# Copying the first expert's weights of each chunk by DMA inside SBUF instead of on VectorE

**Profiler page.** The page is one execution under the profiler, slowest core; times in us unless marked ns, Lnnn a source line. Parts: engine busy times, 40 slices in busy tenths (PEclk is TensorE's granted clock), DMA queues, the critical chain, the costliest instruction groups (busy, mean ns, idle before and its releaser), DMA issues.

```text
span 470.1 us, 12980 instructions
## 1 busy us (share of the span) xinstructions
PE 442.9 (94%) x3750; PEld 419.4 (89%) x3750; DVE 374.8 (80%) x1541; ACT 360.6 (77%) x981; POOL 296.9 (63%) x303
## 2 busy tenths in 40 slices
PE   3999999999999989989999999999999999999992
PEld 3878888888888778888999999999999999999992
DVE  3699999999999978989977777777776776786761
ACT  3878778788877778866777878878878788788771
POOL 0664777777777675357777777565556565565563
PEclk9999999999999999999999999999999999999998
DMA  7954676667545341222232222222222222122100
GB/s 221 319 138 137 208 219 209 189 198 215 157 143 159 95 125 42 60 77 78 86 95 84 88 77 82 73 78 71 64 77 86 56 83 74 56 81 66 47 35 0
DMA packets 66902, 52.22 MB, mean 111 GB/s; under 512 B 10681, under 2 KB 62531, under 8 KB 66833
## 3 DMA queue, kind: packets, MB, share of 16 engines
q1 hardware_dynamic: 56736, 34.19, 26.1%
q0 software_dynamic: 9088, 17.07, 10.2%
q10 hardware_dynamic: 1008, 0.14, 0.2%
HBM read 30.53 MB, written 22.66 MB: 113 GB/s over the span
## 4 chain that ended last, share of the span: by engine, by line
PE 61%; DVE 30%; issue 4%; ACT 1%; DMA 1%; DVEq 1%; POOL 1%; POOLq 0%; ACTq 0%
PE bank L1313 26%; PE bank L1299 17%; DVE row L710 7%; PE bank L1294 5%; DVE pr L680 3%; PE bank L1275 3%; PE bank L1217 3%; DVE st L687 3%; DVE st L718 3%; PE bank L1198 2%; DVE onehot L854 1%; PE bank L1253 1%; DVE row L725 1%; PE bank L1242 1%; PE bank L1250 1%
## 5 line engine op out<-in xcount | busy, mean ns | idle before, releaser
L491 POOL DMA_INDIRECT out_rows<-x_adj,out_ids x156 | 155.4, 996 | 89.0 <-DVE x_adj L1041 49.0
L586 ACT ACTIVATE gT<-bank,wbuf 128x256 f32<-128x256 f32 (+1 forms) x368 | 132.2, 442 | 54.5 <-PE bank L1299 38.7
L482 POOL DMA_INDIRECT rows_by_group<-row,pos x128 | 126.0, 984 | 63.2 <-issue 39.6
L1313 PE MATMUL bank<-wbuf,gT 128*128 128x128 f32 x1248 | 154.3, 275 | 0.4 <-ACT gT L586 0.4
L1313 PEld LDWEIGHTS bank<-wbuf,gT 128*128 128x128 f32 x1248 | 146.8, 192 | 0.9 <-ACT gT L586 0.6
L1299 PE MATMUL bank<-xsT,w1buf 128*128 128x256 f32 x768 | 106.0, 286 | 0.5 <-issue 0.5
L1299 PEld LDWEIGHTS bank<-xsT,w1buf 128*128 128x128 f32 x768 | 94.6, 188 | 1.0 <-issue 0.7
L1032 DVE TENSOR_TENSOR xsT<-bank,xsT 128x256 fp32r<-128x256 f32 x64 | 27.0, 422 | 42.2 <-ACT xsT L575 41.8
L521 ACT ACTIVATE gz<-x_adj,bias,rstd 128x128 f32<-128x128 f32 x128 | 52.4, 481 | 0.6 <-DVE bias L700 0.6
L1041 DVE TENSOR_TENSOR x_adj<-bank,xb 128x256 f32<-128x256 f32 (+1 forms) x92 | 35.2, 382 | 18.6 <-issue 14.5
L988 DVE TENSOR_SCALAR xs<-rows 128x128 f32<-128x128 f32 x156 | 48.5, 354 | 0.3 <-issue 0.3
(11 more groups left out here) (147 smaller groups left out, 652.4 us busy)
## 6 DMA issues: line engine op xcount, KB each, us to landing
rows<-rows_by_group SPq DMA_DIRECT2D x64, 132.0 KB
x_adj<-in_x SPq DMA_DIRECT2D x32, 256.0 KB, 3.8
x_adj<-in_adj SPq DMA_DIRECT2D x32, 256.0 KB, 3.8
rows_by_group<-pad_rows SPq DMA_DIRECT2D x14, 264.0 KB
out_rows<-x_adj,out_ids POOLq DMA_INDIRECT x156, 2.3
rows_by_group<-row,pos POOLq DMA_INDIRECT x128, 2.6
rows<-rows_by_group SPq DMA_DIRECT2D x28, 66.0 KB
experts<-in_L_ffn_W SPq DMA_DIRECT2D x1, 1024.0 KB, 6.1
```

The lines of the kernel that those rows point to most:

```text
L482: pool.indirect_dma_start(rows_dram, bass.IndirectOffsetOnAxis(ap=pos[:, pair % 4, g:g + 1], axis=0), row[:, r, b, E:E + ROW], None).then_ ...
L491: pool.indirect_dma_start(out, bass.IndirectOffsetOnAxis(ap=out_ids[:, c % IDBUFS, j:j + 1], axis=0), ob[:, m, j], None, bounds_check=TOKE ...
L586: last = act.activation(gT[:, t, s, h, 0:size], ps_h[t][s][:, h, 0:size], ACT.Gelu, bias=wbuf[:, m, s, PACK - HT + h:PACK - HT + h + 1])
L1313: last = pe.matmul(ps_y[t][:, j], gT[:, t, s, h, j * P:(j + 1) * P], wbuf[:, m, s, HID + h * P:HID + (h + 1) * P], start=s + h == 0, stop= ...
```

**Starting point.**

| what | value |
|---|---|
| time, median of 3 executions (range) | 472.23 us (472.15 to 472.24) |
| time of the profiled execution | 472.05 us |
| its span | 470.1 us |
| busy: TensorE, VectorE, ScalarE, GpSimd | 442.9, 374.8, 360.6, 296.9 us |
| 140 to 180 us: TensorE, VectorE busy | 36.57, 36.90 us |
| 180 to 225 us: TensorE, VectorE busy | 41.44, 40.13 us |
| 260 to 300 us: TensorE, VectorE busy | 40.00, 31.31 us |
| DMA engines' mean busy share, 225 to 460 us | 0.17 to 0.31 |
| 256 KB load of `x` in the first stage, from issue to landing, median | 3.8 us |
| queue of SyncE, 225 to 460 us | 8.39 MB in 14.0% of the time of 16 DMA engines |
| granted TensorE clock, mean | 0.995 |

**Computes.**

```python
def _L0_gnn_ref(x, adj, ...):
    h = layer_norm(x, ln_gamma, ln_beta)
    agg = einsum('bij,bjh->bih', adj, h)
    conv = einsum('bkh,ho->bko', agg, W_rel) + b_rel + einsum('bkh,ho->bko', h, W_root)
    return x + relu(conv)

def _L0_ffn_ref(x, Wg, bg, W1, b1, W2, b2):       # E = 8, D = 128, H = 256, K = 2
    gate_scores = x @ Wg + bg
    _, idx = top_k(gate_scores, K)
    mask = one_hot(idx, E).sum(axis=-2)
    h = gelu(einsum('td,edh->teh', xf, W1) + b1[None])
    y = einsum('teh,ehd->ted', h, W2) + b2[None]
    return einsum('ted,te->td', y, mf)

x = x + _L0_gnn_ref(_layernorm(x), adj, ...)
x = x + _L0_ffn_ref(_layernorm(x), ...)
```

**Patch.** The first expert's weights of every chunk are copied from one place of SBUF to another by two DMAs on SyncE's queue (for a narrow chunk, by one). SyncE reads the number of the expert from the chunk table, waits for `down(c - 4)`, and starts the transfers in front of the loading of the rows of chunk c + 4. VectorE's `first_weights` is gone, and so are ScalarE's copies of the first weights of chunks 0 and 1. TensorE and ScalarE wait for the transfers by one semaphore for each buffer.

```diff
+def first_weights_in(c):
+    return 16 * sum(tiles(i) for i in range(c % BUFS, c + 1, BUFS))
...
-        w1buf = sb("w1buf", [P, BUFS, 2, 2, HID], F32R)
+        w1buf = sb("w1buf", [P, BUFS, 2, 2, HID])
...
+            def weights(c):                                   # SyncE
+                m, skip = c % BUFS, LEFT_OUT[tiles(c)]
+                if c >= BUFS:
+                    sp.wait_ge(s_y, c + 1 - BUFS)
+                (e,) = values(mybir.EngineType.SP, c, slice(1, 2, 1), E - 1)
+                if tiles(c) == CJ:
+                    sp.dma_start(w1buf[:, m, 0].rearrange("p w c -> p (w c)"),
+                                 w1_hl[:, bass.ds(e, 1)].rearrange("p o w c -> p (o w c)").bitcast(F32))\
+                        .then_inc(s_w[m], 16)
+                sp.dma_start(wbuf[:, m, 0, skip:PACK],
+                             experts[:, bass.ds(e, 1), skip:PACK].rearrange("p o c -> p (o c)")).then_inc(s_w[m], 16)
+
+            sp.wait_ge(s_exp, 16 * EXPERT_LOADS)
+            sp.wait_ge(s_b2, 2)
+            for c in range(BUFS):
+                weights(c)
...
-            for c in range(EARLY):
+            for c in range(ROWBUFS):
                 load_rows(c)
+            for c in range(ROWBUFS, EARLY):
+                weights(c - BUFS)
+                load_rows(c)
+            weights(EARLY - BUFS)
 
             sp.wait_ge(s_tbd, 1)
             sp.dma_start(chunk_rows[:, EARLY:CHUNKS], chunk_cols[EARLY:CHUNKS, 0:4]).then_inc(s_tbm, 16)
+            weights(EARLY - BUFS + 1)
             sp.wait_ge(s_tbm, 32)
...
-            for c in range(EARLY, CHUNKS):
-                load_rows(c)
+            for c in range(EARLY, CHUNKS + BUFS):
+                if c >= EARLY + 2:
+                    weights(c - BUFS)
+                if c < CHUNKS:
+                    load_rows(c)
...
-                    weights(0, 0)                             # ScalarE, in the last slots of the first stage
                 if n == UNITS - 1:
-                    weights(0, 1).then_inc(s_w2, 1)
+                    weights(0)
                     experts_of(1)
-                if n == UNITS:
-                    weights(1, 0)
...
-            def first_weights(c):                             # VectorE
-                m, skip = c % BUFS, LEFT_OUT[tiles(c)]
-                if c >= BUFS:
-                    dve.wait_ge(s_y, c + 1 - BUFS)
-                e = nc.s_assert_within(numbers[c][0], 0, E - 1, skip_runtime_bounds_check_because="the table holds experts")
-                if tiles(c) == CJ:
-                    dve.tensor_copy(w1buf[:, m, 0], w1_hl[:, bass.ds(e, 1)].rearrange("p o w c -> p (o w) c"))
-                dve.tensor_copy(wbuf[:, m, 0, skip:PACK],
-                                experts[:, bass.ds(e, 1), skip:PACK].rearrange("p o c -> p (o c)")).then_inc(s_w, 1)
...
-                if c >= AHEAD:
-                    pe.wait_ge(s_w, c + 1 - AHEAD)
+                pe.wait_ge(s_w[m], first_weights_in(c))
                 pe.wait_ge(s_w2, c + 1)
```

More of the change, by code:

```diff
@@ L58 @@
 GW = E + P
-AHEAD = 2
 PADS = 14
@@ L348, in build @@
         s_rows = sems("rows_in", ROWBUFS)
-        s_w = sem("weights_copied")
+        s_w = sems("first_weights_in", BUFS)
         s_xs = sem("chunk_normed")
@@ L556, in experts_of, with weights @@
             def experts_of(c):
-                chosen[c] = values(mybir.EngineType.Activation, c, slice(1 if c < AHEAD else 2, 3, 1), E - 1)
-            def weights(c, s):
+                chosen[c] = values(mybir.EngineType.Activation, c, slice(2, 3, 1), E - 1)
+            def weights(c):
                 m = c % BUFS
@@ L563, in weights @@
                     act.wait_ge(s_y, c + 1 - BUFS)
-                e = chosen[c][s if c < AHEAD else 0]
+                (e,) = chosen[c]
                 skip = LEFT_OUT[tiles(c)]
                 if skip:
-                    act.activation(w1buf[:, m, s], w1_hl[:, bass.ds(e, 1)].rearrange("p o w c -> p (o w) c"), ACT.Copy)
-                return act.activation(wbuf[:, m, s, skip:PACK],
-                                      experts[:, bass.ds(e, 1), skip:PACK].rearrange("p o c -> p (o c)"), ACT.Copy)
+                    act.activation(w1buf[:, m, 1].bitcast(F32R),
+                                   w1_hl[:, bass.ds(e, 1)].rearrange("p o w c -> p (o w) c"), ACT.Copy)
+                act.activation(wbuf[:, m, 1, skip:PACK],
+                               experts[:, bass.ds(e, 1), skip:PACK].rearrange("p o c -> p (o c)"), ACT.Copy)\
+                    .then_inc(s_w2, 1)
             def chunk_xT(c):
@@ L578, in gelus @@
                 t, m, size = c % 2, c % BUFS, tiles(c) * P
-                if c >= AHEAD:
-                    act.wait_ge(s_w, c + 1 - AHEAD)
+                act.wait_ge(s_w[m], first_weights_in(c))
                 act.wait_ge(s_h, c + 1)
@@ L607, in _ @@
                     experts_of(0)
-                    weights(0, 0)
                 if n == UNITS - 1:
-                    weights(0, 1).then_inc(s_w2, 1)
+                    weights(0)
                     experts_of(1)
-                if n == UNITS:
-                    weights(1, 0)
                 if n >= 3:
                     stds2(n - 3)
-            weights(1, 1).then_inc(s_w2, 1)
+            weights(1)
             chunk_xT(0)
@@ L626, in _ @@
             gelus(1)
-            weights(2, 1).then_inc(s_w2, 1)
+            weights(2)
             experts_of(3)
@@ L632, in _ @@
                 if c < CHUNKS:
-                    weights(c, 1).then_inc(s_w2, 1)
+                    weights(c)
                     if tiles(c) == CJ:
@@ L994, in chunk_rest @@
                 m, nt, i = c % ROWBUFS, tiles(c), c % IDBUFS
-                g = numbers[c][-1]
+                (g,) = numbers[c]
                 if c < EARLY:
@@ L1010, in numbers_of @@
                     dve.wait_ge(s_tbm, 32)
-                numbers[c] = values(mybir.EngineType.DVE, c, slice(3 if c < AHEAD else 1, 4, 2), NG - 1)
-            def first_weights(c):
-                m, skip = c % BUFS, LEFT_OUT[tiles(c)]
-                if c >= BUFS:
-                    dve.wait_ge(s_y, c + 1 - BUFS)
-                e = nc.s_assert_within(numbers[c][0], 0, E - 1, skip_runtime_bounds_check_because="the table holds experts")
-                if tiles(c) == CJ:
-                    dve.tensor_copy(w1buf[:, m, 0], w1_hl[:, bass.ds(e, 1)].rearrange("p o w c -> p (o w) c"))
-                dve.tensor_copy(wbuf[:, m, 0, skip:PACK],
-                                experts[:, bass.ds(e, 1), skip:PACK].rearrange("p o c -> p (o c)")).then_inc(s_w, 1)
+                numbers[c] = values(mybir.EngineType.DVE, c, slice(3, 4, 1), NG - 1)
             def low_part(c):
@@ L1150, in _ @@
                 steps(1)
-            first_weights(2)
             low_part(2)
@@ L1158, in _ @@
             numbers_of(3)
-            first_weights(3)
             steps(4)
@@ L1177, in _ @@
                 steps(count)
-                if c < CHUNKS:
-                    first_weights(c)
                 if c == 4:
@@ L1298, in up @@
                         for w, v in ((0, 0), (0, 1), (1, 0)):
-                            last = pe.matmul(ps_h[t][s][:, h], w1buf[:, m, s, w, h * P:(h + 1) * P],
+                            last = pe.matmul(ps_h[t][s][:, h], w1buf[:, m, s, w, h * P:(h + 1) * P].bitcast(F32R),
                                              xsT[:, t, v], start=w + v == 0, stop=w == 1)
```

**After the run.** The kernel now needs 0.92% less time.

The changed kernel takes 467.63 us (median of 6 executions, 467.11 to 468.97), the kernel before beside it 471.96 us (471.49 to 472.24): 4.3 us less, a ratio of 0.9908 with a 95% interval of 0.9893 to 0.9923.

The account below looks back on a forecast made before the run. TensorE was taken to bound the second stage from 225 us on, with VectorE the fuller engine from 180 to 225 us. The sum was 472.2 - 2.7 + 0.5 = 470.0 us; predicted 470.1 us, 8 in 10 between 468.4 and 473.0.

Parts of the forecast that it names:

- From 225 us on TensorE bounds the kernel: Second stage from 225 us: TensorE busy all 40.00 us of a 40 us stretch, so copies taken off VectorE bring nothing.
- The prize between 180 and 225 us: 180 to 225 us, VectorE the fuller engine: TensorE's idle 3.6 us is all that can be gained, 2.7 us counted.
- ScalarE's two copies less: Before 185 us: two copies fewer on ScalarE counted as nothing, since VectorE sets that pace.
- The transfers land in an estimated 4.5 us: From `down(c - 4)` to landing: about 2.9 us fixed plus 1.6 us for moving bytes, inside a lead of about 7 us.
- The strongest way to the other side: Transfers over 6.5 us, TensorE waiting about 0.5 us on some 50 chunks, near 495 us; slower by over 0.2%: 0.16.
- the tail: Last four narrow chunks, where the lead is under 4 us: 0.5 us added to the time.

**Why the forecast had the direction right and the size wrong.**

The main cause of the 4.3 us is VectorE's time for the copies of chunks 2 to 12, about 0.75 us a chunk, in the stretch from 181 to 225 us, where TensorE waited for VectorE. Putting that time back by copies nobody reads costs 3.4 us (472.17 against 468.78 us for the same kernel without them). The second cause is that ScalarE no longer copies chunk 0's first weights in one of the last slots of the first stage, 1.1 us in the trace. With ScalarE's copies for chunks 0 and 1 put back the kernel took 468.48 us, 0.85 us more than the whole change, and 1.1 us more than a kernel measured beside it that has the transfers for chunks 0 to 12 alone (467.35 us).

- *From 225 us on TensorE bounds the kernel, so relief of VectorE pays nothing there.* Right. From the matmul in front of chunk 13 to the last one it takes 233.1 us before and after, and with the transfers in chunks 13 to 91 alone the kernel took 472.38 us beside 472.22. Of the 40 us taken off VectorE's busy time, most lay in this stretch, and were worth nothing.
- *The prize between 180 and 225 us is TensorE's idle time there, 3.6 us, of which 2.7 can be had.* This step failed: the idle time between TensorE's matmul records was taken for the whole prize, and it was not. The stretch became 3.9 us shorter, more than all the idle time that the table showed. The two rows below give the busy times of that stretch (TensorE's matmuls, its weight loads, then the other engines), the first before and from 180 us on, the second after and from the first matmul on `w1buf` on, both up to 225 us. TensorE idles neither from 180 us to that matmul before, nor between 225 us and the matmul in front of chunk 13:

```profile
180.00:225.00 45.00, 41.44 (x366) 39.53 (x365) 40.12 (x174) 33.94 (x84) 26.88 (x28) 1.00 0.22 66
...
181.30:225.00 43.70, 42.90 (x389) 41.97 (x388) 36.70 (x163) 35.94 (x90) 27.53 (x29) 1.00 0.50 159
```

  By its matmuls TensorE's idle time fell from 45 - 41.44 = 3.56 to 43.70 - 42.90 = 0.80 us, by 2.8 us. In that measure the 2.7 us were right, and the measure was too small. By its weight loads the idle time fell from 45 - 39.53 = 5.47 to 43.70 - 41.97 = 1.73 us, by 3.7 us, which is nearly the whole gain. One wait shows the difference: at 221.87 us the kernel before has the matmul of the transposes idle for 0.56 us, and at 221.84 us the weight load of the same transposes idle for 0.72 us, both behind VectorE. The matmul record ahead still counts as busy when its successor is already late: a record lasts 275 ns, while matmuls follow each other every 113 ns or so (40.00 us for 355 of them from 260 to 300 us). The number of matmuls says the same: 84 + 117 from 200 to 225 us before, 95 + 135 after, 29 more, by that pace an estimated 29 x 0.113 = 3.3 us in these 25 us alone. The Trainium skill says in "Perfetto Trace Analysis", section "Tensor Engine Instruction (MATMUL, LD_WEIGHTS)", that the profiler computes a matmul's end and does not observe it; the 0.56 and 0.72 us of one and the same wait fit that. The reason given for counting 2.7 and not 3.6 us, that some waits run through the transposes and ScalarE, did not hold: of the 3.3 us that weight loads of the transposes waited for VectorE nothing is left, and the idle time that remains lies elsewhere. That 2.7 and 2.8 us agree is luck.
- *ScalarE's two copies less count as nothing, since VectorE sets that pace.* This step failed. ScalarE's copies for chunk 0 stood in its queue in front of the normalized rows, and TensorE waited 0.94 us for these rows at 168.86 us; the step between two groups of transposes there is 6.61 us before and 5.51 us after. VectorE was full on the average of this stage, but in this slot the chain ran through ScalarE: a row of averages was taken for the chain of one slot.
- *The transfers land in an estimated 4.5 us, a wide lead is 7 us, so it fits, but the last narrow chunks add 0.5 us.* The judgement was right, the size of the latency was not. By the packets in the changed kernel's trace the last one of a wide chunk's second transfer ends a median of 3.1 us after the end of the second matmuls that release it (0.4 us to the first issue, 0.7 us to the second, 1.9 us from there to the end). The estimate was a fixed 2.9 us, read from the issue of one small transfer to the next load, plus 1.6 us for moving the bytes; together they were 1.4 us too much, and which of the two was too large was not measured. The DMA engines were busy 0.61 of the time, where about 0.7 was forecast. The 0.5 us for the last narrow chunks, with leads under 4 us, was mis-sized too: they cost nothing, for after 225 us TensorE's matmuls wait only once, 0.4 us for ScalarE.
- *The strongest way to the other side: the transfers take over 6.5 us and the time is near 495 us.* It did not happen, but it was one chunk away. With the release put one chunk later, and so 3.5 us less lead, the kernel took 519.93 us: 44 waits of 0.94 us on the mean, and stretches at a lower clock behind them.

The sum again, with measured terms: -3.9 (VectorE, 181 to 225 us) - 1.1 (ScalarE) + 0.0 (the tail) = -5.0 us. The medians differ by 4.3 us, and by 4.9 us (472.22 and 467.35) for the kernel with transfers in chunks 0 to 12 alone. What remains is less than the spread between executions of the changed kernel (467.11 to 468.97 us), and start-up moves by up to 2 us, as the last section tells. The three terms that the forecast had wrong all lay on the same side: 1.2 us too little for VectorE, 1.1 for ScalarE and 0.5 for the tail.

**What to carry to other kernels.**

Find for each stage which engine the others wait for, and value a copy by the stage in which it stands: here 11 chunks' copies in the stretch where TensorE waited for VectorE, and chunk 0's two on ScalarE in front of a waited-for result, were worth all of the gain, and 79 chunks' copies under a full TensorE were worth nothing. To size such a gain on TensorE, take the idle time of its weight loads (here it fell by 3.7 us for a gain of 3.9), or compare the number of matmuls per us with a stretch that runs without waits, and not the idle time between its matmul records (2.8 us). When a copy goes to a queue, the lead has to cover release, issue and landing (3.1 us for 385 KB here): with a lead of 7 us it was free, with one of about 3.4 us it cost 52 us (519.93 against 467.63).

**What the runs showed of the hardware.**

**A tiny VectorE instruction can last as long as a GpSimd instruction.** The profiled execution of the changed kernel is late from its first 32 us on, in code that the change does not touch: near 163 us the same matmul stands at 164.02 us, against 162.25 us before. The timeline of the changed kernel, VectorE and then GpSimd:

```profile
16.91 4.16 DVE L729 SCALAR_TENSOR_TENSOR kappa<-rstd,std 128x4 f32<-128x4 f32 x1
...
16.87 4.18 POOL L493 TENSOR_TENSOR w_hl<-experts,w_hl 128x2048 fp32r<-128x2048 f32 x1
```

The same instructions before:

```profile
17.79 0.15 DVE L702 SCALAR_TENSOR_TENSOR kappa<-rstd,std 128x4 f32<-128x4 f32 x1
...
22.15 2.06 DVE L702 SCALAR_TENSOR_TENSOR kappa<-rstd,std 128x4 f32<-128x4 f32 x1
...
17.94 4.17 POOL L464 TENSOR_TENSOR w_hl<-experts,w_hl 128x2048 fp32r<-128x2048 f32 x1
```

This operation on 4 elements a partition takes 0.15 us in the gap before GpSimd's long instruction, and 4.16 us when it starts 0.04 us behind that instruction; it then ends 0.02 us after it. The 2.06 us at 22.15 us lie beside GpSimd's next instruction, which runs for 2.10 us from 22.09 us on. GpSimd's start hangs on when the experts' weights have come in, which moved from 14.90 to 17.04 us (start of its first copy) among the traces of this case, and with it the part of VectorE's work that is caught. So the same code can take a different time: the first matmul on `w1buf` starts at 179.3, 179.3, 179.4, 179.6 and 181.3 us in five kernels of this case whose work ahead of it is the same, and the last of them is the one with the 4.16 us. That this alone makes the difference was not tried. The Trainium skill says in "SBUF — State Buffer", section "SBUF: two separate sides", that VectorE and GpSimd share one pair of ports, which the first to start holds for its whole instruction, among others when VectorE has two inputs in SBUF and GpSimd reads SBUF, as here; the 4.16 us beside 4.18 us agree.

**Matmuls depend a little on where their operands lie in SBUF.** Two unused buffers, together 8 KB a partition, declared in front of `xs` and `xsT`, lengthened the long part from 233.1 to 234.1 us, in two kernels alike, with no wait behind it; the median record of the matmuls on `w1buf` is 281 ns in both, and 279 or 280 ns in the kernels without the buffers. Which operand's place does it, and why, was not tried. An experiment that adds a buffer needs a run with the buffer alone beside it.

**Transfers inside SBUF did not slow TensorE.** With the DMA engines busy 0.61 of the time in place of 0.26 (260 to 300 us), TensorE ran the same 355 matmuls in the same 40 us. In this stretch ScalarE's GELU on 256 columns took 474 ns on the mean before and after, and VectorE's residual 425 ns; only VectorE's normalizing of rows took 381 in place of 369 ns, and why was not tried.
